# Graph layers on one core: the row maxima of the attention layer are negated by a maximum over one element instead of a multiplication by minus one

### What is the reference?

```python
def _L1_gnn_ref(seq_inputs, Wq, bq, Wk, bk, Wv, bv, Wf, bf, graph_mask):
    q = _heads(seq_inputs @ Wq + bq)
    k = _heads(seq_inputs @ Wk + bk)
    v = _heads(seq_inputs @ Wv + bv)
    scores = jnp.einsum('bhqd,bhkd->bhqk', q, k) / np.sqrt(HEAD_SIZE)
    bias = jnp.where(graph_mask, 0.0, NEG)[:, None]
    probs = jax.nn.softmax(scores + bias, axis=-1)
    ctx = jnp.einsum('bhqk,bhkd->bhqd', probs, v)
    ...
    return ctx @ Wf + bf
x = _layernorm(x + _L0_gnn_ref(x, adj, ...), axis=-1)
x = _layernorm(x + _L1_gnn_ref(x, ..., adj), axis=-1)
x = _layernorm(x + _L2_gnn_ref(x, adj, ...), axis=-1)
x = _layernorm(x + _L3_gnn_ref(x, adj, ...), axis=-1)
```

### Which lines change?

The instruction that writes `neg_max` was a multiplication of the two columns of `row_max` by -1.0. It becomes a maximum over an axis of one element, with the sign of the result turned. It runs on the same engine, at the same place in its order, with the same waits and signals; 192 of them run, one for each head of each graph.

```diff
                     last.then_inc(max_found_att.sem, 1)
                     dve.wait_ge(max_found_att.sem, max_found_att.at(g, h + 1))
-                    nc.vector.tensor_scalar(neg_max[:, h % 2, :], row_max[:, h % 2, :], -1.0, None, ALU.mult)\
-                        .then_inc(max_ready.sem, 1)
+                    nc.vector.tensor_reduce(neg_max[:, h % 2, :], row_max[:, h % 2, :].rearrange("p (t o) -> p t o", o=1),
+                                            AX.X, ALU.max, negate=True).then_inc(max_ready.sem, 1)
```

### What does the profiler show before the change?

One profiled execution on the slowest core, in us unless ns is written; L12 is line 12 of the kernel. 1 busy time (PEld: TensorE's weight loads), 2 busy tenths in 40 slices (PEclk: granted clock), 3 DMA queues, 4 the chain that ended last, 5 costly groups with the idle time before them and its releaser, 6 DMA issues. The chain is left out here.

```text
span 2415.1 us, 72718 instructions
## 1 busy us (share of the span) xinstructions
PE 2299.8 (95%) x26432; PEld 1800.4 (75%) x26432; DVE 2090.1 (87%) x4620; ACT 1530.9 (63%) x2699; POOL 1436.6 (59%) x1329
## 2 busy tenths in 40 slices
PE   7899999996999999999997989999999999999996
PEld 5777777775777777777775767777777777777774
DVE  5999999997777778777875799999999999999997
ACT  4666666664656666666665566666666666666664
POOL 2677777775333333333332467777777777777776
PEclk9999999998999999999998999999999999999998
DMA  2322222222212112111211222222222222222221
GB/s 75 97 84 76 70 83 76 70 83 62 64 56 62 49 54 62 49 55 61 62 49 41 74 67 71 83 76 70 83 76 71 85 77 70 83 76 70 83 76 56
DMA packets 150322, 168.35 MB, mean 70 GB/s; under 512 B 45270, under 2 KB 150240, under 8 KB 150240
## 3 DMA queue, kind: packets, MB, share of 16 engines
q1 hardware_dynamic: 115424, 158.84, 21.4%
q10 hardware_dynamic: 34816, 8.40, 1.5%
HBM read 115.68 MB, written 50.33 MB: 69 GB/s over the span
## 5 line engine op out<-in xcount | busy, mean ns | idle before, releaser
L1376 DVE SCALAR_TENSOR_TENSOR buf_a<-ps_b,mask 128x512 f16<-128x512 f32 x1152 | 766.2, 679 | 74.9 <-PE ps_b L724 70.4
L724 PE MATMUL ps_b<-s_parts,pick 128*128 128x256 f16 x2304 | 441.1, 273 | 19.9 <-DVE buf_a L1376 19.6
L748 PEld LDWEIGHTS ps_o<-buf_b,buf_a 128*128 128x128 f16 x9216 | 414.0, 97 | 52.6 <-DVE buf_a L1376 0.2
L748 PE MATMUL ps_o<-buf_b,buf_a 128*128 128x66 f16 x9216 | 451.1, 193 | 0.1
L724 PEld LDWEIGHTS ps_b<-s_parts,pick 128*128 128x128 f16 x2304 | 208.7, 98 | 119.8 <-DVE buf_a L1376 18.2
L1210 ACT ACTIVATE probs<-masked,neg_max 128x256 f32<-128x256 f32 x384 | 173.5, 501 | 160.4 <-DVE neg_max L1482 157.2
L263 PE MATMUL ps_h<-w_hi,x_hi 128*128 128x384 f16 x762 | 252.5, 331 | 12.0 <-DVE x_lo L1349 9.0
L264 PE MATMUL ps_h<-w_lo,x_hi 128*128 128x384 f16 x762 | 252.5, 331 | 0.0
L265 PE MATMUL ps_h<-w_hi,x_lo 128*128 128x384 f16 x762 | 252.4, 331 | 0.0
L1679 POOL TENSOR_TENSOR buf_d<-buf_d,buf_c 128x768 f32<-128x768 f32 x96 | 242.1, 2522 | 0.6
L1072 ACT ACTIVATE th<-ps_h 128x768 f32<-128x768 f32 x96 | 77.9, 811 | 214.9 <-PE ps_h L265 214.9
(11 more groups left out here) (134 smaller groups left out, 6139.7 us busy)
## 6 DMA issues: line engine op xcount, KB each, us to landing
x_kept<-x_out SPq DMA_DIRECT2D x96, 384.0 KB, 2.6
x_in<-x_kept SPq DMA_DIRECT2D x96, 384.0 KB, 3.4
x_res<-x_kept SPq DMA_DIRECT2D x96, 384.0 KB, 3.2
x_in<-in_x SPq DMA_DIRECT2D x32, 384.0 KB, 3.4
x_res<-in_x SPq DMA_DIRECT2D x32, 384.0 KB, 3.2
out_x<-x_out SPq DMA_DIRECT2D x32, 384.0 KB, 2.5
mask<-in_adjT ACTq DMA_DIRECT2D x96, 64.0 KB, 2.0
pick<-s_parts SPq DMA_DIRECT2D x192, 6.0 KB
```

The costliest lines, as they stand in the source:

```text
L724: last = nc.tensor.matmul(ps_b[:, h % 2, m * N:(m + 1) * N], pick[:, g.p, h, m * P:(m + 1) * P], s_parts[:, g.p, :], start=True, stop=True)
L748: last = nc.tensor.matmul(sums[:, t, h % HALF].rearrange("p r e -> p (r e)"), w_att[:, h % NW, m, t * P:(t + 1) * P], vals[g.p][:, r, m, h ...
L1376: nc.vector.scalar_tensor_tensor(w_att[:, h % NW], ps_b[:, h % 2, :].rearrange("p (m n) -> p m n", m=NT), 0.0, mask[:, g.p], op0=ALU.is_lt ...
```

### What were the times without the change?

| quantity | value |
|---|---|
| time, median of 3 runs | 2417.84 us (2412.73 to 2418.38) |
| the profiled execution's own time | 2416.93 us |
| its span in the trace | 2415.1 us |
| PE busy | 2299.8 us (95%) |
| PE weight loads busy | 1800.4 us (75%) |
| DVE busy | 2090.1 us (87%) |
| ACT busy | 1530.9 us (63%) |
| POOL busy | 1436.6 us (59%) |

### Did it help?

New time over old: 0.9963, so close to no change.

The changed kernel takes 2407.91 us (median of 6 runs, 2402.86 to 2409.68) against 2417.32 us before, 9.4 us less. The ratio is 0.9963, 95% interval 0.995 to 0.9976. That is just beyond the 0.3% that the prediction called faster, though the interval's upper end, 0.9976, is not.

The account below looks back on a forecast made before the run. PE was taken to bound layer 1. With 16 x 0.51 = 8 us on the path, a 12.6 us ceiling and little given back, 8.5 us was taken: 2417.8 - 8.5 = 2409.3 us, range 2403 to 2417.

Parts of the forecast that it names:

- the 0.3% that the prediction called faster: Whole kernel: a time below 2410.6 us counted as faster, given a chance of 0.57; within 0.3% had 0.39.
- It is the form of the multiplication that waits, and it waits for POOL: Negation on DVE: the multiplication's form stalls until POOL's split of q ends, some 31 us of stalls over 192 negations.
- The maximum lasts about as long as an unstalled negation: New instruction on DVE: expected not to wait for POOL and to last about as long as an unstalled negation, usually 0.17 us.
- PE waits 0.51 us for the exponentials in every second graph, so 16 x 0.51 = 8 us lie on the path: PE ahead of the transposes in layer 1: a 0.51 us wait once in every two graphs, 8 us on the path.
- Little is given back, since PE's later waits are for other things: PE after the transposes: later waits have other reasons, so little of the gain is lost; 8.5 us taken in all.
- At most the 12.6 us of PE's waits for exponentials: PE in layer 1: all its waits for late exponentials, 12.6 us, were taken as the ceiling of the gain.
- The slower case: Maximum on DVE: 0.2 us more fixed cost each and waiting for POOL, 13 us more, 2431 us; slower had chance 0.04.

### Why was the prediction right, and where its path fell short?

**The main cause.** In the kernel before, the multiplication by minus one of head 2's two maxima stalled on DVE in 29 of 32 graphs, in 28 of them until POOL's 1.65 us instruction for the fp16 rest of q had ended (in the first graph until another POOL instruction had). The longer stalls (1.44 us) and the shorter ones (0.93 us) came in turn. The stall made two things late, the exponentials on ACT and the reading of the next graph's k on DVE, and PE, which bounds this layer, needs both. The maximum over one element never stalls: the longest of 192 takes 157 ns. Those 32 negations took 35.9 us in sum before and 4.9 after. With the change the graphs of layer 1 follow each other after 21.70 and 22.24 us instead of 21.77 and 22.81, and the kernel takes 2407.9 us instead of 2417.3 (ratio 0.9963, 0.995 to 0.9976). With the change for head 2 alone it took 2408.3 us (ratio 0.9972), and for the five other heads alone 2415.6, no difference (ratio 1.0001; the kernel before took 2415.0 beside these two).

**"It is the form of the multiplication that waits, and it waits for POOL": right.** With the multiplication kept and POOL's instruction held back until the negations were done, 190 of 192 took 0.17 us. With the multiplication kept but split into two of one column each, none of 384 was longer than 156 ns, though 90 ran wholly within such a POOL instruction, and the kernel took 2406.1 us (ratio 0.996). So neither the arithmetic as such nor the number of instructions matters here: what stalls is a multiplication over two columns while POOL works. The Trainium skill, SBUF — State Buffer, section "Who interferes with whom", describes such a wait by a pair of SBUF ports that DVE and GpSimd share under an exclusive lock: a `tensor_scalar` may enter a mode that takes it, of two instructions that want it the later one "fully blocks", and a `tensor_reduce` on trn2 never contends. The traces agree on both: the multiplication at 846.30 us ended at 847.74, 0.02 us after POOL's instruction at 847.72, and the maximum at 842.47 us took 0.15 us in the middle of such an instruction.

**"The maximum lasts about as long as an unstalled negation": right,** 155 ns against 170.

**"PE waits 0.51 us for the exponentials in every second graph, so 16 x 0.51 = 8 us lie on the path": near in size, incomplete in cause.** The gain for two graphs is 0.64 us, not 0.51, of which 0.07 comes in the graph in which PE's transposes waited for nothing. The step that fell short named one line of the path where there were two that ended together. Counted from the first masking instruction of head 2 (the write of `masked` at 845.49 us in the lines below) to the first weight load of the projection of the next graph's v:

| kernel | exponentials start | k kept by DVE | PE waits before the transposes | PE starts the projection of v |
|---|---|---|---|---|
| before, longer stall | 2.28 us | 3.91 to 5.17 | 0.51 | 5.23 |
| before, shorter stall | 1.78 | 3.41 to 4.67 | 0 | 4.72 |
| with the change | 1.37 | 3.04 to 4.31 | 0 | 4.66 |
| with the change, DVE made late behind the negations | 1.36 | 3.83 to 5.09 | 0 | 5.14 |
| with the change, ACT made late ahead of the exponentials | 2.21 | 3.04 to 4.31 | 0.43 | 5.04 |

The first two rows of the table are read from these lines of before (the rows of the two stalls are 845.49 to 850.72 us and 868.31 to 873.02 us):

```profile
845.49 0.42 DVE L1477 CUSTOM_DVE_ANT_0 masked<-ps_b,neg_mask 128x256 f32<-128x256 f32 x1 [0.98 <-issue]
...
849.40 1.26 DVE L1466 TENSOR_SCALAR qk_raw<-ps_h,bias_col 128x256 f32<-128x256 f32 x3
...
850.72 0.10 PEld L263 LDWEIGHTS ps_h<-w_hi,x_hi 128*128 128x128 f16 x1
...
868.31 0.42 DVE L1477 CUSTOM_DVE_ANT_0 masked<-ps_b,neg_mask 128x256 f32<-128x256 f32 x1 [0.98 <-issue]
...
869.11 0.93 DVE L1482 TENSOR_SCALAR neg_max<-row_max 128x2 f32<-128x2 f32 x1
...
870.08 1.80 ACT L1210 ACTIVATE probs<-masked,neg_max 128x256 f32<-128x256 f32 x4 [0.31 <-DVE neg_max L1482]
...
871.71 1.26 DVE L1466 TENSOR_SCALAR qk_raw<-ps_h,bias_col 128x256 f32<-128x256 f32 x3
...
873.02 0.10 PEld L263 LDWEIGHTS ps_h<-w_hi,x_hi 128*128 128x128 f16 x1
```

The last column carries the gain: 5.23 + 4.72 before against 2 x 4.66 is 0.63 us for two graphs, of the 0.64. The projection of v needs the buffer that k is read from. In the graph with the longer stall k was done at 5.17 us and PE started 0.06 us later, just as its own work, pushed back by the wait for the exponentials (4.66 + 0.51 = 5.17), was done too. A wait that is hidden behind another has no idle time in the trace, and so late k could not be seen among PE's waits before the change. Each costs time alone: with only DVE late, in all graphs, the kernel took 2419.9 us (ratio 1.002) and PE waited 15.2 us for k; with only ACT late, in all graphs, it took 2417.4 us (ratio 1.001) and PE waited 16.6 us for exponentials. In both the whole gain was gone. The change moved both, because the stall lay ahead of both. That the sum over the exponentials alone came near is in part luck: had the exponentials alone come earlier and k stayed as late as it was, PE would have started at 5.23 us all the same, 0.06 us behind k. In the graph with the shorter stall k alone ended the wait: 4.67 + 0.05 = 4.72, against 4.66 where PE is bound by its own work.

**"Little is given back, since PE's later waits are for other things": right, but only because k came earlier as well.** Where the stall was removed by holding POOL back, k came later, PE's wait for it grew from 1.1 to 15.3 us, and the kernel was slower than before (2421.1 us, ratio 1.0024) although the negations no longer stalled.

**"At most the 12.6 us of PE's waits for exponentials": it held, but is no true ceiling,** since late k isn't in it: the graphs with the shorter stall gained 0.07 us without any such wait. That wait fell by 9.2 us. A second one, for the rests of the transposed exponentials, fell by 6.3 us, but these 15.5 us are not the gain. The 0.28 us waits of the second kind cost PE almost nothing: from the weight load that began before one to the projection's next first weight load PE took 0.72 us before (850.94 to 851.66) and 0.66 us with the change (846.59 to 847.25), so each was worth 0.06 us.

**The slower case did not come,** since the maximum has no larger fixed cost and doesn't wait for POOL.

**What stays open.** In single executions the rest of the kernel, behind the last negation of layer 1, took from 1100.3 to 1107.4 us with the same code; head 2 of the layer's last graph came 28.2 us behind that of the graph before it in the kernel before, and 25.3 us with the change for the five other heads alone, though the stalls were the same. The share of the start and the end of layer 1 in the gain isn't settled for that reason. The steady graphs carry some 0.64 us for each two, which over 32 would be 10.2 us, within the 5.8 to 12.1 us that the ratio's interval gives.

### What carries over to other kernels?

A tiny instruction with a mean twice its median (here 335 and 170 ns) may stall now and then: look up the longest ones, and see which other engine's instruction ends at the same moment. Then ask for another form of the same work (here a maximum, or one column at a time) before moving the other engine, whose later end can cost more than the stall. And before pricing a stall by the one wait that the trace shows, list everything that stands behind it on the stalled engine and when PE needs each: two lines that end within 0.1 us of each other are both the path, and taking away only one can gain next to nothing.

### What did the runs show of the hardware that I had not expected?

- A multiplication of 128x2 fp32 from SBUF to SBUF stalled behind POOL (up to 1.58 us); the same of 128x1 never did, in 384 instructions (142 to 156 ns), 90 of them wholly within a POOL instruction of 1.65 us. One column more makes the difference.
- The masking instruction (128x256, one operand from PSUM) took its usual 0.42 us under the same POOL instructions, in all 15 places where it ran wholly within one.
- Of PE's 0.28 us waits for the rests of head 2, only 0.06 us each was lost: the stretch around one took 0.72 us with it and 0.66 without.
- A multiplication that no longer stalls can leave the next one to stall: with the change for head 2 alone, that of head 3 took 0.47 us in every second graph. DVE's idle time ahead of k, 0.25 us, took that up, and the kernel was as fast as with the whole change.
